# A two-layer graph kernel: layer 0's columns and the sort's compares in one stream, x and the sums in one tile

### Which function is being tuned?

```python
edge_index = jnp.stack([src, dst])
h = jnp.maximum(_layernorm(x, axis=-1), 0.0)
x = x + _L0_gnn_ref(h, edge_weight, edge_attr_3, edge_index, w1, b1, w2, b2)
h = jnp.maximum(_layernorm(x, axis=-1), 0.0)
x = x + _L1_gnn_ref(h, edge_index, w, fc_w, fc_b, bias)
# layer 0: R = relu(weight @ w1 + b1) @ w2 + b2 (384 per edge)
#          msg = products of R, the spherical harmonics of the vector and h[src]
#          out = zeros.at[dst].add(msg)
# layer 1: attention of 4 heads over the edges of each src, h[dst] weighted,
#          segment sums over src, mean of the heads, plus bias
```

### What does the change do?

The sort's work is cut into slots: 19 before layer 0's first products, then one after each column's products, so that a compare's begin (mask, min, max) and its end (the predicated copy of the payload) stand in successive slots. A turn takes three slots, and both its transposes go to one PSUM bank. x is gathered straight into the tile that also takes the sums, the indices are used where they lie, and the rings, their staging copies and the loops with registers are gone. The order of the distance loads and of the copies of x on SyncE's queue is another.

```diff
+TURN_SLOTS = 3
+TURN_LEAD = 5
+EARLY_SLOTS = 19
...
+def sort_slots():
+    slots, begun, turned, slot, half, open_compare = [[]], [], [], 0, 0, None
+    for kind, arg in SORT_PLAN:
+        if open_compare is not None:
+            slots[slot].append(("end", open_compare, half, len(begun)))
+            half, open_compare = 1 - half, None
+        if kind == "flip":
+            slots[slot].append(("flip", arg, half, 0))
+        elif kind == "turn":
+            turned.append(slot)
+            slot += TURN_SLOTS
+            slots += [[] for _ in range(TURN_SLOTS)]
+            slots[slot].append(("take", None, half, len(turned)))
+        else:
+            slots[slot].append(("begin", arg, half, 0))
+            begun.append(slot)
+            open_compare = arg
+            slot += 1
+            slots.append([])
...
@@ sync
-            dist_load(0, 0)
-            dist_load(1, 1)
-            for part in range(COPY_PARTS):
-                rows = bass.ds(part * NODES // COPY_PARTS, NODES // COPY_PARTS)
-                if part:
-                    sp.wait_ge(sorting, part * SORT_STEPS // COPY_PARTS)
-                sp.dma_start(nodes1[rows].rearrange("(a b) d -> a (b d)", a=200),
-                             x[rows].rearrange("(a b) d -> a (b d)", a=200)).then_inc(copied, DMA)
+            def copy_nodes(part):
+                sp.wait_ge(x_in[0], GATHERED * (part + 1))
+                some = bass.ds(part * NODES // COPY_PARTS, NODES // COPY_PARTS)
+                sp.dma_start(nodes1[some].rearrange("(a b) d -> a (b d)", a=200),
+                             x[some].rearrange("(a b) d -> a (b d)", a=200)).then_inc(copied, DMA)
+
+            for n in range(CHUNKS):
+                dist_load(n)
+                if 2 <= n < 2 + COPY_PARTS:
+                    copy_nodes(n - 2)
             sp.dma_start(nodes1[NODES:NODES + SLOTS].rearrange("(a b) d -> a (b d)", a=784),
                          x[0:SLOTS].rearrange("(a b) d -> a (b d)", a=784)).then_inc(copied, DMA)
             sp.wait_ge(sorting, SORT_STEPS)
             sorted_pairs(sorted_out, srcorder_in, key_ext[:], pay[:])
-            with sp.Fori(1, CHUNKS // 2) as i:
-                dist_load(2 * i, 0)
-                dist_load(2 * i + 1, 1)
@@ gpsimd
+            for n in range(CHUNKS):
+                if n >= 2:
+                    pool.wait_ge(x_in[n % 2], GATHERED * (n // 2))
+                for c in range(n * GROUP, (n + 1) * GROUP):
+                    pool.indirect_dma_start(x_src[:, c], None, x,
+                                            bass.IndirectOffsetOnAxis(ap=idx_src[:, c:c + 1], axis=0)
+                                            ).then_inc(x_in[n % 2], DMA)
             pool.wait_ge(copied, (COPY_PARTS + 1) * DMA)
+            for n in range(CHUNKS):
                 pool.wait_ge(rows_ready, n + 1)
+                if n >= 2:
+                    pool.wait_ge(rows_out[n % 2], GATHERED * (n // 2))
+                for c in range(n * GROUP, (n + 1) * GROUP):
+                    pool.indirect_dma_start(nodes1, bass.IndirectOffsetOnAxis(ap=idx_dst[:, c:c + 1], axis=0),
+                                            rows[:, c], None, compute_op=ALU.add).then_inc(rows_out[n % 2], DMA)
@@ scalar
+            for n in range(1, CHUNKS + 1):
+                slot = EARLY_SLOTS + (n - 1) * GROUP
...
+                if n < CHUNKS:
+                    squares(n, 0, HALF)
+                    sort_slots(slot + 3, slot + 4)
+                    squares(n, HALF, GROUP)
+                    sort_slots(slot + 4, slot + 5)
+                    deviations(n)
+                    sort_slots(slot + 5, slot + 6)
+                    hidden_layer(n)
+                    sort_slots(slot + 6, slot + 11)
+                    spread_features(n)
...
@@ vector, products
                        bc(V[:, b, k], 2, MUL), ALU.mult).then_inc(prod_done, 1)
                     if t < len(between) and between[t]:
                         between[t]()
+                    sort_slot(EARLY_SLOTS + n * GROUP + k)
```

More of the change, by code:

```diff
@@ L79, in turn @@
             plan.append(("turn", None))
-            flipped = plan[-2][0] == "flip"
-            turns.append((steps - (not flipped), steps - flipped, half))
+            turns.append((steps, half))
             return steps + 1
@@ L85, in compare @@
             plan.append(("compare", distance))
-            copies.append((steps, half, plan[-2][0] == "turn"))
+            copies.append((steps, half, len(turns) if plan[-2][0] == "turn" else 0))
             return steps + 4, 1 - half
@@ L114 @@
 SORT_PLAN, SORT_STEPS, SORT_END, SORT_TURNS, SORT_COPIES = sort_plan()
+def sort_slots():
[17 more added lines that the diff above has]
+            slots.append([])
+    slots[slot].append(("end", open_compare, half, len(begun)))
+    assert 1 - half == SORT_END and len(begun) == len(SORT_COPIES) and len(turned) == len(SORT_TURNS)
+    return slots, begun, turned
+SORT_SLOTS, COMPARE_SLOTS, TURN_AT = sort_slots()
+assert len(SORT_SLOTS) <= EARLY_SLOTS + COLS and EARLY_SLOTS <= TURN_AT[0] and TURN_AT[-1] - EARLY_SLOTS + TURN_LEAD < COLS
 def graph_layers(nc, x, src, dst, attr, ew, w1, b1, w2, b2, w, fcw, fcb, bias, eye, posn, flips, out):
@@ L159, in graph_layers @@
         vec = sb("vec", [P, COLS, 3])
-        vsq = sb("vsq", [P, COLS, 3])
-        vn = sb("vn", [P, 3, COLS])
         src_f = sb("src_f", [P, COLS])
@@ L178, in graph_layers @@
         stage_x = sb("stage_x", [P, 2, GROUP], I32)
-        stage_add = sb("stage_add", [P, 2, GROUP], I32)
-        rowring = sb("rowring", [P, 2, GROUP, FEAT])
         def carver(arena):
@@ L204, in graph_layers @@
         carve = carver(arena0)
-        xring = carve([2, GROUP, FEAT])
         xc = carve([2, GROUP, FEAT])
@@ L302, in graph_layers @@
         psX = ctx.enter_context(nc.psum_tensor("psX", [P, 512], F32))
-        swaps = psR[:, :, 0:P].bitcast(I32)
+        swaps = [psT[:, k * P:(k + 1) * P].bitcast(I32) for k in range(2)]
         lgts = psT[:, 320:448].rearrange("p (b c) -> p b c", b=2)
@@ L328, in graph_layers @@
         r_pay_copied, pay_copied = sem("r_pay_copied"), sem("pay_copied")
-        r_sort_turned, sort_turned = ([sem(f"{n}_{what}") for what in ("keys", "payloads")]
-                                      for n in ("r_sort_turned", "sort_turned"))
+        r_sort_turned, sort_turned = sem("r_sort_turned"), sem("sort_turned")
         r_sorting, r_built, r_stored, r_order_in, r_indexed, r_staged, r_unpacked = map(
@@ L338, in graph_layers @@
         dist_turned, dist_copied, dist_stored = map(sem, ("dist_turned", "dist_copied", "dist_stored"))
-        pool_turn, staged = sem("pool_turn"), sem("staged")
+        pool_turn = sem("pool_turn")
         x_in = [sem("x_in0"), sem("x_in1")]
@@ L346, in graph_layers @@
             sem, ("hid_ready", "radial_ready", "prod_done", "preadded", "reduced", "q_done", "posted"))
-        x_saved = sem("x_saved")
         masked, joined, summed_up = ([sem(f"{n}{k}") for k in range(2)] for n in ("masked", "joined", "summed_up"))
@@ L350, in graph_layers @@
         carry_out = [sem("carry_out0"), sem("carry_out1")]
-        act_turn, rows_ready = sem("act_turn"), sem("rows_ready")
+        rows_ready = sem("rows_ready")
         rows_out = [sem("rows_out0"), sem("rows_out1")]
@@ L479, in _, with dist_load @@
             sp.wait_ge(dist_stored, 2 * DMA)
-            def dist_load(n, b):
-                if not isinstance(n, int) or n >= 2:
+            def dist_load(n):
+                if n >= 2:
                     sp.wait_ge(hid_ready, n - 1)
-                sp.dma_start(distb[:, b], dist_row[chunk_cols(n)].rearrange("c p -> (c p)")
-                             .partition_broadcast(HIDDEN)).then_inc(dist_bc[b], DMA)
-            dist_load(0, 0)
-            dist_load(1, 1)
-            for part in range(COPY_PARTS):
-                rows = bass.ds(part * NODES // COPY_PARTS, NODES // COPY_PARTS)
-                if part:
-                    sp.wait_ge(sorting, part * SORT_STEPS // COPY_PARTS)
-                sp.dma_start(nodes1[rows].rearrange("(a b) d -> a (b d)", a=200),
-                             x[rows].rearrange("(a b) d -> a (b d)", a=200)).then_inc(copied, DMA)
+                sp.dma_start(distb[:, n % 2], dist_row[chunk_cols(n)].rearrange("c p -> (c p)")
+                             .partition_broadcast(HIDDEN)).then_inc(dist_bc[n % 2], DMA)
+            def copy_nodes(part):
[7 more added lines that the diff above has]
+                    copy_nodes(n - 2)
             sp.dma_start(nodes1[NODES:NODES + SLOTS].rearrange("(a b) d -> a (b d)", a=784),
@@ L582, in _ @@
             pool.wait_ge(idx_src_ready, 1)
[L583 to L600, removed]
+            for n in range(CHUNKS):
[5 more added lines that the diff above has]
+                                            ).then_inc(x_in[n % 2], DMA)
             pool.wait_ge(copied, (COPY_PARTS + 1) * DMA)
-            def add_rows(n, b):
```

(223 more changed lines are left out.)

### What does the profiler show before the change?

The page is one execution under the profiler, slowest core; times in us unless marked ns, Lnnn a source line. Parts: engine busy times, 40 slices in busy tenths (PEclk is TensorE's granted clock), DMA queues, the critical chain, the costliest instruction groups (busy, mean ns, idle before and its releaser), DMA issues.

```text
span 1417.3 us, 10804 instructions
## 1 busy us (share of the span) xinstructions
PE 559.5 (39%) x2732; PEld 468.9 (33%) x2732; DVE 754.4 (53%) x1626; ACT 350.4 (25%) x1287; POOL 1093.0 (77%) x998
## 2 busy tenths in 40 slices
PE   0111089788888888000044444432322322322200
PEld 0000058677667767000033334421321321321200
DVE  6998578777677767200377775535135135135000
ACT  2333355333443340000022222212112112112000
POOL 6777777888888888887777777777777777777775
PEclk9999999889978989555555555555555555555555
DMA  4343321222322222224166662110110110110100
GB/s 138 105 137 105 94 44 39 25 21 21 34 21 21 21 9 9 9 9 82 46 185 184 186 186 80 41 41 13 40 40 15 39 41 13 40 41 13 37 11 10
DMA packets 62398, 79.57 MB, mean 56 GB/s; under 512 B 43572, under 2 KB 57541, under 8 KB 60372
## 3 DMA queue, kind: packets, MB, share of 16 engines
q1 hardware_dynamic: 6788, 49.61, 12.1%
q0 software_dynamic: 53552, 15.87, 11.5%
q10 hardware_dynamic: 2016, 13.65, 2.4%
HBM read 46.16 MB, written 49.28 MB: 67 GB/s over the span
## 4 chain that ended last, share of the span: by engine, by line
POOL 41%; issue 13%; DMA 0%; POOLq 0%
POOL arena L633 26%; POOL out_dram L641 14%; POOL nodes L609 1%; DMA nodes<-carry,idx_carry 0%; POOLq L119 0%; POOL end_state L662 0%; POOL out_dram L666 0%; POOL end_row L649 0%; POOLq L629 0%; POOLq L638 0%; POOLq L661 0%; POOLq L645 0%
## 5 line engine op out<-in xcount | busy, mean ns | idle before, releaser
L609 POOL DMA_INDIRECT nodes<-rowring,stage_add x196 | 325.5, 1661 | 59.7 <-issue 59.7
L592 POOL DMA_INDIRECT arena<-in_x_dram,stage_x x196 | 194.1, 990 | 61.9 <-issue 60.7
L641 POOL DMA_INDIRECT out_dram<-rows,idx_out x196 | 193.1, 985 | 59.8 <-issue 59.8
L633 POOL DMA_INDIRECT arena<-nodes,idx_src x196 | 185.6, 947 | 63.8 <-issue 62.1
L633 POOL DMA_INDIRECT arena<-nodes,idx_dst_s x196 | 185.1, 945 | 59.7 <-issue 59.7
L880 PE MATMUL psM<-w2p,arena 65*128 65x384 f32 x392 | 184.8, 561 | 61.5 <-DVE prods L1181 46.7
L1343 DVE TENSOR_REDUCE lsum<-arena 128x28 f32<-128x896 f32 x14 | 15.2, 1084 | 302.8 <-DMA arena<-nodes,idx_dst_s 302.7
L891 PEld LDWEIGHTS psR<-prods,ident 128*128 128x128 f32 x896 | 131.4, 205 | 42.8 <-issue 9.8
L944 PE MATMUL psR<-ident,arena 128*128 128x128 f32 x56 | 19.0, 443 | 313.9 <-DVE arena L1359 313.9
L891 PE MATMUL psR<-prods,ident 128*128 128x112 f32 x896 | 129.7, 287 | 1.5 <-DVE prods L1187 1.5
L972 PE MATMUL psR<-ident,hd 128*128 128x128 f32 x112 | 30.9, 432 | 217.5 <-DVE hd L1395 217.5
(11 more groups left out here) (222 smaller groups left out, 1290.0 us busy)
## 6 DMA issues: line engine op xcount, KB each, us to landing
states<-hd ACTq DMA_DIRECT2D x14, 952.0 KB, 3.8
nodes<-in_x_dram SPq DMA_DIRECT2D x5, 2500.0 KB, 10.6
prods<-nodes SPq DMA_DIRECT2D x10, 1250.0 KB, 7.9
out_dram<-prods SPq DMA_DIRECT2D x10, 1250.0 KB, 7.8
arena<-dist_row SPq DMA_DIRECT2D x14, 448.0 KB, 4.3
arena<-in_x_dram,stage_x POOLq DMA_INDIRECT x196
nodes<-in_x_dram SPq DMA_DIRECT2D x1, 3136.0 KB, 20.0
nodes<-rowring,stage_add POOLq DMA_INDIRECT x196, 3.0
```

The lines of the kernel that those rows point to most:

```text
L592: pool.indirect_dma_start(xring[:, b, t], None, x, bass.IndirectOffsetOnAxis(ap=stage_x[:, b, t:t + 1], axis=0)).then_inc(x_in[b], DMA)
L609: pool.indirect_dma_start(nodes1, bass.IndirectOffsetOnAxis(ap=stage_add[:, b, t:t + 1], axis=0), rowring[:, b, t], None, compute_op=ALU.a ...
L633: pool.indirect_dma_start(lring[:, b, k * GROUP + t], None, nodes1, bass.IndirectOffsetOnAxis(ap=idx[:, c:c + 1], axis=0)).then_inc(l_in[b ...
L641: pool.indirect_dma_start(out, bass.IndirectOffsetOnAxis(ap=idx_out[:, c:c + 1], axis=0), rows[:, c], None, bounds_check=bound, oob_is_err ...
```

### How long did it take before?

| what | value |
|---|---|
| median of 3 runs | 1419.37 us (1418.54 to 1421.97) |
| profiled execution, its own time | 1419.07 us |
| its span | 1417.3 us |
| GpSimd busy | 1093.0 us (77%) |
| VectorE busy | 754.4 us (53%) |
| TensorE busy | 559.5 us (39%) |
| ScalarE busy | 350.4 us (25%) |
| mean DMA rate | 56 GB/s |

### What happened to the run time?

The kernel now needs 7.6% more time.

The changed kernel takes 1527.72 us (median of 4 runs, 1526.73 to 1528.24), the kernel before 1418.95 us beside it. The ratio is 1.0764, 95% interval 1.0747 to 1.078: slower by 7.6%. The profiled spans are 1526.4 and 1417.3 us, 109.1 us apart.

A forecast was written before the change was run, and what follows sets the result against it. GpSimd's queue was taken to bound the kernel: adds wait for the last copy of x until 418 us, take about 370, and end at 788 instead of 654, +134 us. Forecast 1553 us, range 1522 to 1585.

The forecast's parts named there:

- GpSimd's queue bounds the kernel, so a faster layer 0 gains nothing: Gathers, then adds into nodes1, on GpSimd's queue bound the kernel; nearly nothing the change saves lies on that path.
- When the last distance load can go: On SyncE's queue: the load waits for chunk 11's hidden layer, ScalarE's turn at about column 145 of 196, 386 us plus lag.
- The first product: Layer 0's first product, after 19 early slots, the first gather and its statistics: put at 48 us.
- The 145 columns up to ScalarE's turn: Layer 0 columns before the hidden layer of chunk 11: 101 with a compare at 2.5 us, 44 at 1.95, together 338 us.
- the lag and issue behind them: Delay between column 145 and the issue of the last copy of x: some 12 us.
- The copy takes 20 us, as before: Last copy of x into nodes1, behind the distance loads: 20 us, so the adds begin at 418 us.
- The adds lose less to VectorE and take 370 us instead of 385: 196 adds into nodes1 on GpSimd's queue: less loss to a busy VectorE, about 370 us, ending at 788 instead of 654.
- Layer 1 stays: Layer 1, after the adds: unchanged, bound by the same GpSimd queue.
- The way to the other side, the copy in time and the kernel at 1405 us: Column 145 done by some 235 us, adds start at 269, kernel about 1405 us; chance of faster by over 0.3%: 0.02.

### Why was the prediction right, and where its sizes were off?

The prediction said slower, 1553 us in a range of 1522 to 1585; measured were 1527.7. The direction and the cause held. The main cause of the 109 us is the place of one DMA: the last of six copies of x into nodes1 was moved behind all distance loads. It went out at 384.0 us, and the adds, which wait for all six, stood still for 108.6 us. With this one copy issued early, at 195 us, and nothing else altered, the changed kernel took 1431.3 us, and the kernel before, in the same set of runs, 1424.9 (1419 in the first set). With the copy issued at 318.6 us it took 1468.6, in a single run.

- *GpSimd's queue bounds the kernel, so a faster layer 0 gains nothing.* It held. Layer 0's last matmuls ended at 462 us instead of 564, and with the copy issued early no add waited for its rows, yet that kernel is still 0.5% slower than the one before.
- *When the last distance load can go.* The step was right, the size too large: the load and the copy behind it were put at 398 us, and the copy went out at 384.0. Three terms of that were off. The first product stood at 51.7 us, not 48. The 145 columns up to ScalarE's turn took 329 us, not 338: their number with a compare was right (102, where 101 were forecast), but such a column took 2.38 us on average, not 2.5, and one without took 2.0, not 1.95. And the lag and issue behind them, put at 12 us, were 2.9: column 145 (counted from 0) began at 381.1 us, ScalarE ran the hidden layer at 381.6, and SyncE issued the load and then the copy as soon as it was done. That is 4 us more, 9 less and 9 less.

These are the lines behind it, columns and compares whose instruction started before the load (count, shortest, median and longest in ns, first and last start), from the view of each instruction:

```profile
L1224 DVE TENSOR_TENSOR prods<-psM,arena x147: 359/420/441, 51.7 to 381.9; 128x256 f32<-128x256 f32 x147
```

```profile
L1150 DVE COPY_PREDICATED pairs<-psT,pairs x102: 381/439/461, 53.2 to 380.0; 128x256 f32<-128x256 int32 x102
```

```profile
L723 ACT ACTIVATE arena<-arena,b1c,w1c x1: 1868/1868/1868, 381.6 to 381.6; 64x1792 f32<-64x1792 f32 x1
```

- *The copy takes 20 us, as before.* It was 14.4 us from issue to the first add. Before, it was issued directly behind another copy of 2.5 MB on the same queue; after, behind a small load.
- *The adds lose less to VectorE and take 370 us instead of 385.* They took 368.3. That held, and the runs with a shortened addition, below, showed which instruction they lose most to.
- *Layer 1 stays.* From the last add to the end 763.2 us before and 759.8 after.
- These terms make the 25 us between 1553 and 1528: 14 for the load, 6 for the copy, 2 for the adds, 3 for the rest.
- *The way to the other side, the copy in time and the kernel at 1405 us,* had a wrong number. It took for granted that the gathers end at 269 us as before and that the queue loses fewer slow issues. With the copy early the first add began at 293 us and the kernel took 1431 us, some 6 us of which are the difference between the two sets of runs (the ratio was 1.0048). Where layer 0 begins sooner, it slows the gathers instead of the adds. The trace before had shown the stretched issues already, as a mean of 1661 ns where the median is 1553, and I did not ask what they overlap. In the changed kernel this miss was hidden, since the gathers' 21 us fell into the wait for the copy.

What stretches the issues most is a 1.56 us addition on VectorE, of the two halves of layer 0's second products, with both inputs in SBUF, twice a chunk. It is no cause of the 109 us, for both kernels pay for it. With 24 elements instead of 1344 a partition, which leaves most of that sum out, the changed kernel with its last copy early fell from 1431.3 to 1404.7 us and the kernel before from 1424.9 to 1400.8. From the first gather to the last add the queue is busy or between issues in both, but for 2 us at most, so what VectorE's chain saves by it cannot be what the time fell by; the issues on GpSimd became shorter by 28.6 and 19.7 us. Shortening it leaves 3.9 of the 6.4 us between the two kernels, and what makes those was not tested. The Trainium skill, SBUF — State Buffer, section "Who interferes with whom", says that a VectorE instruction with two SBUF inputs contends with a GpSimd instruction that reads SBUF. These traces agree, with an issue of 0.94 us that took 2.98 beside this addition and two shorter instructions of that kind; the indirect DMAs here have their indices in SBUF. The same section reports that a tensor_tensor was not seen to stall a DMA's issue from GpSimd; for the indirect DMAs here the measurement says that it does.

### What carries over to other kernels?

When DMAs share one in-order queue, a copy that somebody waits for must not stand behind loads whose own waits track the progress of another engine; follow the last gate of the bottleneck queue back through every instruction ahead of it. When the time lies on one engine's queue, a faster stage beneath it brought nothing here, and what it does to that queue's own instructions counts: look at their longest against their median, and see what they overlap.

### What did the runs show of the hardware that was not expected?

A GpSimd indirect DMA issue of 0.94 us lasted up to 3.7 us in the changed kernel, and an add of 1.54 us up to 4.2 us with the copy early. Both lie beside the addition, which has two inputs in SBUF, and its followers of the same kind. In the changed kernel no gather away from that addition took more than 0.5 us above its median. The 39 of its 196 gathers that overlap no VectorE instruction with two SBUF inputs lose nothing, 0.002 us at most, and 171 such adds lose 0.1 us in all. 29 of those gathers run beside the products, which have one input in PSUM and one in SBUF. The length seems to count: in the kernel before, the sort's compares also have two inputs in SBUF, at 0.29 us an instruction, and the 136 gathers that ended before layer 0's first product, most of them beside the sort, lost 3.3 us in all.

The copy of 3.1 MB took 14.2 us from issue to landing behind a small load (12.2 us when it was issued at 318.6 us), and 20.0 us behind another copy on its queue. The other runs, where it stood behind another copy as well, agree: 20.8 and 21.3 us with the copy early, with the whole and with the short addition, and 20.5 us in the kernel before with the short one. The lines are of the run with the copy at 318.6 us and of the one with the early copy:

```profile
nodes<-in_x_dram SPq DMA_DIRECT2D x1, 3136.0 KB, 12.2
...
nodes<-in_x_dram SPq DMA_DIRECT2D x1, 3136.0 KB, 20.8
```
